# Third layer's masked experts: rank sums moved ahead of the next layer's weight folds, and sixteen buffers of masked weights in place of six

**Profiler page.** The page is one execution under the profiler, slowest core; times in us unless marked ns, Lnnn a source line. Parts: engine busy times, 40 slices in busy tenths (PEclk is TensorE's granted clock), DMA queues, the critical chain, the costliest instruction groups (busy, mean ns, idle before and its releaser), DMA issues. The chain is left out here.

```text
span 1331.1 us, 30242 instructions
## 1 busy us (share of the span) xinstructions
PE 1229.7 (92%) x12658; PEld 920.9 (69%) x12658; DVE 799.8 (60%) x1511; ACT 590.2 (44%) x1070; POOL 378.7 (28%) x323
## 2 busy tenths in 40 slices
PE   6999998989999999999999889999988888999988
PEld 3479994559977577888857667888774445676545
DVE  5774566863364764633448565998635675864762
ACT  3632334684554774333333431232523453662751
POOL 0155303036630001555420005554103043532100
PEclk9999999999999999999999999999998999999999
DMA  4000004046015001000074080000035422210000
GB/s 126 4 2 4 4 4 128 1 99 143 1 42 173 2 2 36 1 0 1 1 176 158 1 267 1 1 1 1 2 117 168 124 58 51 57 26 32 2 1 32
DMA packets 81047, 68.36 MB, mean 51 GB/s; under 512 B 24968, under 2 KB 76880, under 8 KB 80784
## 3 DMA queue, kind: packets, MB, share of 16 engines
q1 hardware_dynamic: 78096, 63.63, 16.9%
q0 software_dynamic: 768, 2.10, 0.5%
q10 hardware_dynamic: 2048, 0.70, 0.2%
HBM read 53.82 MB, written 8.39 MB: 47 GB/s over the span
## 5 line engine op out<-in xcount | busy, mean ns | idle before, releaser
L1972 PE MATMUL ps<-rounded 128*128 128x512 f32 x384 | 91.2, 393 | 2.0 <-POOL rounded L2005 1.0
L1705 PE MATMUL ps<-fixed 128*128 128x512 bf16 x361 | 88.9, 387 | 1.8 <-PEq L78 1.8
L1359 POOL TENSOR_TENSOR fixed<-fixed,cross 128x768 f32<-128x768 f32 x32 | 58.9, 1840 | 100.6 <-DVE cross L1308 100.6
L1972 PEld LDWEIGHTS ps<-rounded 128*128 128x128 f32 x384 | 70.9, 188 | 20.2 <-POOL rounded L2005 5.4
L1273 PE MATMUL ps<-rounded 128*128 128x256 f32 x576 | 76.8, 287 | 3.3 <-DVE cross L1304 3.3
L1273 PEld LDWEIGHTS ps<-rounded 128*128 128x128 f32 x576 | 70.8, 191 | 8.3 <-issue 6.7
L2005 POOL TENSOR_TENSOR rounded<-weights,rounded 128x256 fp32r<-128x256 f32 x32 | 23.6, 760 | 171.5 <-ACT rounded L2023 171.5
L1705 PEld LDWEIGHTS ps<-fixed 128*128 128x128 bf16 x361 | 34.8, 100 | 37.7 <-issue 6.8
L1338 ACT COPY cross<-ps 128x256 f32<-128x256 f32 x32 | 11.9, 373 | 109.1 <-PE ps L1282 109.1
L2112 DVE TENSOR_TENSOR work<-work,ps 128x512 f32<-128x512 f32 x32 | 22.0, 687 | 62.0 <-ACT work L2040 59.9
L1282 PE MATMUL ps<-fixed,work 128*128 128x256 f32 x192 | 49.5, 394 | 7.8 <-POOL fixed L1359 7.5
(11 more groups left out here) (497 smaller groups left out, 3031.3 us busy)
## 6 DMA issues: line engine op xcount, KB each, us to landing
weights<-in_L_ffn_masksT SPq DMA_DIRECT2D x32, 256.0 KB, 6.1
weights<-in_L_ffn_fc_w SPq DMA_DIRECT2D x16, 256.0 KB
weights<-in_L_xattn_Wq SPq DMA_DIRECT2D x2, 2048.0 KB, 10.2
weights<-in_L_xattn_WoT SPq DMA_DIRECT2D x2, 2048.0 KB, 10.8
work<-work SPq DMA_DIRECT2D x64, 64.0 KB, 2.0
sorted_in<-work SPq DMA_DIRECT2D x1, 3072.0 KB, 16.2
work<-sorted_in SPq DMA_DIRECT2D x12, 256.0 KB, 3.0
sorted_out<-work SPq DMA_DIRECT2D x12, 256.0 KB, 2.1
```

The lines of the kernel that those rows point to most:

```text
L1359: nc.gpsimd.tensor_tensor(ro[:, v % 2, :, :], ro[:, v % 2, :, :], sn, ALU.add).then_inc(s["roped"], 1)
L1705: k.nc.tensor.matmul(k.ps[:, bank, :], k.ident16, k.causal, start=True, stop=True)
L1972: last = nc.tensor.matmul(ps[:, 2 * (n % 2) + i, :], a[:, q % 2, i, c, :], b[:, c, half * BANK:(half + 1) * BANK], start=c == 0 and part = ...
```

**Starting point.**

| what | us |
|---|---|
| median of 3 runs (lowest to highest) | 1332.42 (1331.38 to 1336.98) |
| span of the profiled execution | 1331.1 |
| TensorE busy over the span | 1229.7 (92%) |
| VectorE busy over the span | 799.8 (60%) |
| the stage, first routing matmul to last turned rows | 986.7 to 1078.1 |
| eight issues of the scatter on GpSimd | first 2.44, two of 0.96, three of 1.38, 1.16 and 1.18, two of 0.96 |
| first six maskings on VectorE | 1008.3 to 1012.7 |
| granted TensorE clock, 1021 to 1030 / 1030 to 1060 | 0.87 / 1.00 |

**Reference program.**

```python
logits = jnp.einsum('bsd,ed->bse', x, router_w)            # 32 experts
probs = jax.nn.softmax(logits, axis=-1)
top1_w, top1_idx = jnp.max(probs, axis=-1), jnp.argmax(probs, axis=-1)
w_q = jnp.clip(jnp.round(weight / 0.5), -1.0, 1.0)
w_scaled = w_q * scale[:, None]                            # 256 x 256
def body(out, inputs):
    e_idx, mask_e = inputs
    y = jnp.einsum('bsi,oi->bso', x, w_scaled * mask_e)
    sel = (top1_idx == e_idx)[..., None]
    return jnp.where(sel, y * top1_w[..., None], out), None
```

**Modification.** The rank sums come ahead of all four `fold_nope` calls, behind 22 `hold` matmuls in place of 11, one fold and 4. The masked weights get sixteen buffers: eight of their own, four in the room of `hT` (the turned rows, read last by the routing) and four in that of `h` (the normalised rows, which the scatter reads); the first masking into `h`, block 12, waits until the whole scatter has landed (`sent`).

```diff
-    GROUP, LOADS, STORES, TURNED, WEIGHTS = 2, 4, 3, 3, 6
+    GROUP, LOADS, STORES, TURNED = 2, 4, 3, 3
...
-    ys, weight = r.take(STORES, GROUP, D), r.take(WEIGHTS, KC, D)
+    ys = r.take(STORES, GROUP, D)
+    own, turned_rows, rows = r.take(8, KC, D), Region(k.hT.rearrange("p c t -> p (c t)"), KC * TOK), Region(h.rearrange("p j d -> p (j d)"), NT * D)
+    UNSENT = 12
+    weight = [own[:, n] for n in range(8)] + [turned_rows.take(KC, D) for _ in range(4)] + [rows.take(KC, D) for _ in range(4)]
+    WEIGHTS = len(weight)
...
             route_logits(k, pe, w.router, E, s["logits"])
-            hold(k, 4, 11)
-            pe.wait_ge(k.next.keys_sem, 32)
-            fold_nope(0)
-            hold(k, 4, 4)
+            hold(k, 4, 22)
             pe.wait_ge(s["order"], 3)
             pe.wait_ge(s["sel"], 1)
...
             last.then_inc(s["ranks"], 1)
-            for g in range(1, 4):
+            pe.wait_ge(k.next.keys_sem, 32)
+            for g in range(4):
                 fold_nope(g)
...
                 if b >= WEIGHTS:
                     dve.wait_ge(s["y"], (b - WEIGHTS) // 2 + 1)
+                elif b == UNSENT:
+                    dve.wait_ge(s["sent"], 16 * NT)
```

More of the change, by code:

```diff
@@ L2213, in apply @@
                         last = nc.tensor.matmul(ps[own, 4 + b % 4, 0:D], sortedT[:, b % TURNED, c, own],
-                                                weight[:, (2 * b + half) % WEIGHTS, c, :],
+                                                weight[(2 * b + half) % WEIGHTS][:, c, :],
                                                 start=c == 0, stop=c == KC - 1, tile_position=(0, ROWS * half))
@@ L2381, in _ @@
                     dve.wait_ge(s["y"], (b - WEIGHTS) // 2 + 1)
-                nc.vector.tensor_tensor(weight[:, b % WEIGHTS].rearrange("p c o -> p (c o)"), flat[:, bass.ds(at, KC * D)],
+                elif b == UNSENT:
+                    dve.wait_ge(s["sent"], 16 * NT)
+                nc.vector.tensor_tensor(weight[b % WEIGHTS].rearrange("p c o -> p (c o)"), flat[:, bass.ds(at, KC * D)],
                                         w.wT.rearrange("p c o -> p (c o)"), ALU.mult).then_inc(s["masked"], 1)
```

**Outcome.** Change in run time: -0.71%.

The changed kernel took 1327.73 us, the median of five runs (1322.24 to 1328.62), against 1333.77 us (1331.38 to 1336.98) of five runs of the kernel before. The ratio is 0.9929, with a 95% interval of 0.9905 to 0.9954: 0.71% faster, clear of zero and small. The two medians by themselves are 6.04 us or 0.45% apart, at the weak end of that interval, so the sign is known better than the size.

A forecast was written before the change was run, and what follows sets the result against it. Two stretches, one behind the other, were taken to set the end: choice of expert to scatter, and the stream of 24 tiles. Gains of 4.1 - 0.5 + 3.6 = 7.2 us gave 1325.2 us, range 1322.3 to 1329.3.

The forecast's parts named there:

- Both mechanisms: Choice of expert to scatter: earlier rank sums, 4.1 us; stream of 24 tiles: less waiting for masking, 3.6 us.
- The rank sums come earlier: Ahead of the scatter: VectorE, idle 5.10 us for the sums, goes on 4.1 us earlier, and with it the scatter.
- Maskings under the scatter give something back: Under the scatter: twelve maskings instead of six slow issues, three by 0.2 to 0.4 us before; about 0.5 us lost.
- The stream of tiles: 24 tiles: at 1.38 us each the last would start at 1054.3, not 1058.0; gain 3.7 us at most, say 3.6.
- The forecast that 32 remaining maskings stay ahead of TensorE: In the stream: sixteen buffers let ten more blocks be ready; the remaining 32, about 0.8 us each, stay ahead throughout.
- The way to a slower kernel: Scatter meets next layer's weight loads: eight issues at 2.44 us would end some 10 us later, near 1335; slower 0.05.

**Why the prediction held, and where its terms were off.**

It forecast 1325.2 us, a gain of 7.2 on the 1332.42 measured until then, a ratio of 0.9946; the kernel took 1327.73 (ratio 0.9929, interval 0.9905 to 0.9954). Within the stage that the change acts on the gain was 8.13 us: 92.31 us before, from the first routing matmul to the next stage's first matmul, and 84.18 after. Single runs of one kernel differ by 5 us and more, and one term of the forecast was 1.07 us too small, so that the whole time came this close is in part luck. Both mechanisms were right: the rank sums released the scatter earlier, and the stream stopped waiting for masking.

**The main cause.** Two gains, each shown by a run that made it alone. With the rank sums moved and six buffers kept, the stage got 3.70 us shorter; with sixteen buffers and the rank sums in their old place, 4.51. The larger one is this: a masking costs VectorE about 0.81 us on average (42 of them in 34.1 us), of which the multiplication is only 0.69; two make 1.62 us, more than the 1.38 us that TensorE needs for a tile. VectorE's first and last maskings in the stream of the kernel before show the 34.1 us (1023.82 to 1057.92):

```profile
1023.82 5.96 DVE L2382 TENSOR_TENSOR work<-weights,fixed 128x512 f32<-128x512 f32 x8 [11.14 <-PE ps L2213]
...
1054.98 2.94 DVE L2382 TENSOR_TENSOR work<-weights,fixed 128x512 f32<-128x512 f32 x4 [0.33 <-issue]
```

The excess is due to reading each block's place from a table into a register, with the register work that belongs to it. With the rank sums moved, six buffers, and each place a constant, so that this read and work fall away, the stream took 30.45 us; with sixteen buffers and the read it takes 30.46. No run separates the read from the register work behind it. More buffers do not speed up a masking: with sixteen, 32 of them took 26.0 us in the stream, again 0.81 each. They let VectorE do ten more of them in the wait for the sorted rows, where it had stood idle for 11.1 us.

**The rank sums come earlier (forecast 4.1 us).** GpSimd's first issue of the scatter came 4.13 us earlier. VectorE's wait for the sums fell from 5.10 to 0.95 us, since TensorE no longer stands in front of them waiting for the key weights, folding and holding.

**Maskings under the scatter give something back (forecast 0.5).** Twelve maskings in place of six now run while GpSimd issues the scatter. This cost 0.40 us: the eight issues took 12.13 us from the first one's start to the last one's end before, and 12.53 after. With the rank sums moved and six buffers they took 12.12, with sixteen buffers and the sums in their old place 12.53, so the loss belongs to the further maskings.

**The stream of tiles (forecast 3.6, "3.7 us at most").** This term was mis-sized: it measured 4.67, from 35.13 to 30.46 us. The step that failed is the bound: the forecast took 22 steps of 1.38 us, from the second tile's product to the last one's start, as the shortest that the stream can be. Those 1.38 us hold the turning of a later tile's rows. Between the last three products no rows are turned any more, so once nothing waits for masking they run together in 2.81 us, 0.94 each. In the kernel before, they waited for masking, which hid this, 1.0 us in all.

**The forecast that 32 remaining maskings stay ahead of TensorE** held with room: VectorE finished its last one 59.49 us behind the routing matmul, and the last product ended at 64.25. Twelve buffers gave the same stream, 30.46 us, so sixteen are more than is needed; with twelve the last masking ended 1.29 us before the last product did, and fewer were not tried. The forecast took 0.8 us a masking from the trace without asking why it exceeded the multiplication's 0.69; that left the read, which could have been the thing to change, out of sight.

**A term that was missing: the low clock at the head of the stream.** TensorE still stood idle for 4.18 us ahead of the first turned rows, and its clock stood at the lower level (0.50, that is 1.2 GHz) for the first product, which took 1.98 us against 1.77 before. From the end of the scatter's issues to the second product it took 8.18 us, and 7.93 before: 0.25 us lost. The turned rows began 0.15 us sooner behind the last issue (4.27 us against 4.42), but from there to the second product it took 3.91 us against 3.51. So small a size can't be put down to the change: the same stretch took 7.33 to 8.60 us in the six further kernels that were run, and in two of them the low clock reached the second product as well (1.98 and 1.53 us). The terms then close: 4.13 - 0.40 - 0.25 + 4.67 = 8.15, and the store, gather and norm behind only moved (19.91 us before, 19.93 after).

**The way to a slower kernel** did not come. The forecast feared that all eight issues would take the first one's 2.44 us while the next layer's weights still fill the DMA engines; after the first issue of 2.43 us the next two took 0.96 each, although SyncE's loads still moved 0.79 MB then (1001 to 1004 us).

What stays open is the part of the difference that lies outside the stage. The two profiled spans differ by 9.6 us, 0.96 of it ahead of the stage and 0.5 behind it. The mean granted clock was 0.991 and 0.997 in these two executions, which may be all of it; no run isolates it.

**What to carry to other kernels.**

Where one engine prepares operands for another, compare its distance from start to start, not the duration of its instruction, with the consumer's pace: here 0.81 us against 0.69 hid a register read, and without it the stream was 4.7 us shorter. If the producer is only a little too slow, buffers that it can fill while it would stand idle pay for the whole stream; twelve did here, and fewer were not tried. And work that the next stage wants early should not stand in an in-order queue ahead of a short result that another engine waits for.

**What the runs showed of the hardware.**

A read of one word into a register of VectorE's queue took 0.30 us in the median and 0.59 to 0.68 at the longest, by kernel, with 0.19 us of register work behind it; with the read and that work in place, maskings stood about 0.75 us apart even when the multiplication took 0.43. The Trainium skill ("DMA: Bandwidth & Descriptors", section "Latency and other measured facts") gives about 600 ns as the least for a `tensor_load`, and says that the compiler unrolls such loads four times by default to spread the cost. Here only the longest reads came near that figure, so the measured median of 0.30 us decides.

With constant places, and so no read, VectorE's maskings of 0.69 us stood so close under the scatter that four took 2.49 us, 0.62 each: the end of one overlaps the start of the next.

TensorE's clock fell at an idle stretch at the head of the stream. Rows of the changed kernel: stretch us, length, busy us and instructions of each engine, then the granted TensorE clock, DMA share and GB/s.

```profile
1012.00:1016.00 4.00, 0.38 (x3) 0.41 (x4) 2.77 (x4) 0.00 (x0) 0.00 (x0) 0.99 0.54 172
1016.00:1019.30 3.30, 3.22 (x14) 1.36 (x13) 0.03 (x1) 1.25 (x4) 0.00 (x0) 0.50 0.71 215
1019.30:1025.00 5.70, 5.70 (x42) 2.79 (x41) 4.82 (x7) 3.00 (x9) 0.00 (x0) 1.00 0.35 109
```

Most of TensorE's idle 4.18 us lie in the first row, still at the full clock; the low clock covers the next 3.3 us, in which it is busy again, and then 2.4 GHz is back. It does not always fall so late. In the kernel before, where TensorE stood idle for 5.98 us, the clock was at 0.50 during the idle stretch already, and at the first work behind it:

```profile
1016.50:1020.40 3.90, 0.00 (x0) 0.00 (x0) 0.00 (x0) 0.00 (x0) 0.00 (x0) 0.50 0.46 162
1020.46:1023.00 2.54, 2.54 (x12) 1.83 (x14) 0.00 (x0) 1.12 (x3) 0.00 (x0) 0.50 0.78 222
```
